# Issuing the shift of an older unit ahead of the scores of the next one

### What does this kernel compute?

```python
x = x + attn_a(layernorm(x))    # causal, one head
x = x + ffn(layernorm(x))
x = x + attn_b(layernorm(x))    # 16 heads of 8, with relative positions: "POS" in the kernel
x = x + ffn(layernorm(x))
x = x + attn_c(layernorm(x))    # 16 heads of 4: "FULL"
x = x + routed(layernorm(x))
x = x + attn_d(layernorm(x))    # 16 heads of 8, keys j <= i and j >= i - 128: "WINDOW"
x = x + routed(layernorm(x))

# the core of attn_c (attn_d is masked and divides by sqrt(8))
energy = jnp.einsum('nqhd,nkhd->nqkh', q, k)
att = jax.nn.softmax(energy / scale, axis=2)
out = jnp.einsum('nqkh,nkhd->nqhd', att, v)
```

### Which lines change?

In FULL and WINDOW, from the third unit on, shift(k-2) is issued ahead of scores(k), and not behind them. The same instructions run on the same data.

```diff
@@ -293,7 +293,10 @@
     for k in range(last + 1):
         scored, many = k < len(units), units[0][0] != "a"
         tight = scored and units[k][0] == POS and k >= 2
+        early = scored and units[k][0] in (FULL, WINDOW) and k >= 2
         split = 2 if scored and units[k][0] in (FULL, WINDOW) and k >= 1 else 1
+        if early:
+            shift(k - 2)
         if scored:
             scores(k, 0)
             if tight:
@@ -302,7 +305,7 @@
             if not tight:
                 colmax(k, 0)
         order.some(due.get(3 * k, []))
-        if 0 <= k - 2 < len(units) and not tight:
+        if 0 <= k - 2 < len(units) and not tight and not early:
             shift(k - 2)
         if many and not scored:
```

### Where does the old version spend its time?

How to read it: one execution, slowest core, us unless ns; L and a number is a source line. 1 busy time by engine, 2 the same in 40 slices (tenths; PEclk the granted TensorE clock), 3 DMA queues, 4 the chain that set the end, 5 groups by cost and what they waited for, 6 DMA issues and landing times.

```text
span 411.2 us, 9802 instructions; the slowest of 8 cores (406.1 to 411.2 us)
## 1 busy us (share of the span) xinstructions
PE 320.1 (78%) x4102; PEld 265.0 (64%) x4102; DVE 243.3 (59%) x648; ACT 150.7 (37%) x348; POOL 48.4 (12%) x53
## 2 busy tenths in 40 slices
PE   0748886579999999897761899899786459997866
PEld 0436775569999998785651677776575346775755
DVE  4694444526545456555342888889356636987535
ACT  1403122004333433334011466656463102555560
POOL 4370100006740400000000000000000100000000
PEclk9985997869999999998896899999999586999998
DMA  7700005671400300000202000000000186000000
GB/s 171 263 1 2 0 21 142 159 181 41 103 4 14 91 3 2 2 2 12 68 1 57 21 3 2 2 2 4 2 0 2 38 153 118 2 4 2 0 2 27
DMA packets 19147, 17.67 MB, mean 43 GB/s; under 512 B 1184, under 2 KB 18080, under 8 KB 18464
## 3 DMA queue, kind: packets, MB, share of 16 engines
q1 hardware_dynamic: 19104, 17.05, 17.5%
HBM read 12.59 MB, written 4.46 MB: 41 GB/s over the span
## 4 chain that ended last, share of the span: by engine, by line
PE 57%; DVE 15%; ACT 10%; DMA 8%; issue 7%; POOL 1%; SPq 1%; POOLq 0%; DVEq 0%; ACTq 0%
PE SB L837 9%; PE MB L939 8%; PE SB L859 7%; PE SB L808 6%; ACT PT L1075 4%; PE SB L820 4%; DVE xn L1277 3%; DMA QH<-q_scratch 3%; DVE MX L1225 3%; ACT sq L1136 2%; PE TB L737 2%; PE TB L849 2%; DMA QO<-slots_q 2%; PE SB L812 2%; PE SB L745 2%
## 5 line engine op out<-in xcount | busy, mean ns | idle before, releaser
L1075 ACT ACTIVATE PT<-SB 128x512 f32<-128x512 f32 x156 | 84.9, 594 | 111.7 <-PE SB L859 111.5
L1225 DVE TENSOR_REDUCE MX<-SB 128x128 bf16<-128x512 f32 (+3 forms) x122 | 100.2, 825 | 23.5 <-PE SB L808 12.5
L1233 DVE TENSOR_REDUCE NM<-TB 128x2 bf16<-128x256 bf16 (+2 forms) x83 | 38.7, 467 | 34.5 <-PE TB L849 34.2
L859 PE MATMUL SB<-negident_b,NM 128*128 128x256 bf16 (+1 forms) x372 | 50.0, 263 | 9.0 <-DVE NM L1233 9.0
L808 PE MATMUL SB<-QO,KO 128*128 128x128 bf16 x368 | 35.2, 230 | 18.6 <-DMA KO<-slots_k 7.7
L837 PE MATMUL SB<-QH,W 128*128 128x128 f32 x320 | 48.9, 291 | 0.0
L720 POOL TENSOR_TENSOR rs<-var,minus_half 128x2 f32<-128x2 f32 x16 | 11.1, 691 | 277.9 <-DVE nhvar L1259 277.9
L808 PEld LDWEIGHTS SB<-QO,KO 128*128 128x128 bf16 x368 | 23.6, 102 | 31.3 <-issue 17.9
L859 PEld LDWEIGHTS SB<-negident_b,NM 128*128 128x128 bf16 x372 | 31.3, 99 | 16.3 <-DVE NM L1233 11.6
L737 PE MATMUL TB<-ident_b 128*128 128x128 bf16 x550 | 37.1, 229 | 5.8 <-POOL rs L720 5.8
L837 PEld LDWEIGHTS SB<-QH,W 128*128 128x128 f32 x320 | 41.5, 195 | 0.0
(11 more groups left out here) (211 smaller groups left out, 405.9 us busy)
## 6 DMA issues: line engine op xcount, KB each, us to landing
QH<-q_scratch SPq DMA_DIRECT2D x4, 1024.0 KB, 8.7
W<-packed_dram SPq DMA_DIRECT2D x1, 1874.0 KB, 16.0
PT<-packed_dram SPq DMA_DIRECT2D x1, 968.5 KB, 8.5
W<-packed_dram SPq DMA_DIRECT2D x1, 932.0 KB, 10.7
slots_k<-K SPq DMA_DIRECT2D x4, 192.0 KB, 4.5
slots_q<-Q SPq DMA_DIRECT2D x4, 192.0 KB, 3.1
KP<-slots_k SPq DMA_DIRECT2D x4, 192.0 KB
QP<-slots_q SPq DMA_DIRECT2D x4, 192.0 KB
```

The costliest lines, as they stand in the source:

```text
L859: ins = pe.matmul(dst, NM[:, r, i:i + 1].broadcast_to([P, P]), negident_b[:, :].unsqueeze(1).broadcast_to([P, reps, P]), start=False, stop ...
L1075: act.activation(probs(a, 2 * it + hg)[:, t, h0:h0 + nh, i0:i0 + ni], slots(a, r)[:, t, :, :], ACT.Exp, scale=8.0 ** -0.5).then_inc(draine ...
L1225: ins = dve.tensor_reduce(dst, src, AX.X, ALU.max)
L1233: dve.tensor_reduce(NM[:, r, 0:q], TB[:, 0:P * q].rearrange("p (q j) -> p q j", q=q), AX.X, ALU.max).then_inc(rowmax_ready, 1)
```

### What were the times without the change?

| | before |
|---|---|
| time, median of 3 runs | 414.37 us (412.98 to 427.94) |
| profiled execution: its time | 413.35 us |
| profiled execution: span of the slowest core (core 1) | 411.2 us |
| PE busy | 320.1 us (78%) |
| DVE busy | 243.3 us (59%) |
| ACT busy | 150.7 us (37%) |
| chain that ended last: PE, DVE, ACT | 57%, 15%, 10% |

### What was expected?

VectorE and TensorE were taken to share the bound, tied by a loop; the change closes a chain per unit. 7.5 us (full) plus 6 us (windowed) gave +13.5 us, less 1 us: 427 us, range 419 to 433.

### What happened to the run time?

The edit cost 5.6% of the run time.

The kernel with the change takes 436.56 us (median of 4 runs, 435.97 to 437.40) against 413.68 us for the kernel before beside it (median of 4 runs). The ratio is 1.0565, with a 95% interval of 1.0522 to 1.0608: slower by 23 us. One of those 4 runs, at 427.94 us, was in a slower state of the chip: it is not in the ratio, and the median of the other three is 412.98 us.

What follows compares the result with a forecast made beforehand.

Steps and rivals of the forecast that it cites:

- the direction: Whole kernel: slower by over 2% at chance 0.77, within 2% at 0.19, faster by over 2% at 0.04.
- The loop's length: Closed chain per unit: about 2.2 us against 1.95 in full attention, 2.9 against 2.34 in windowed attention.
- The starts: First units of both attentions: no separate price, only the general 0.25 us (30 units) and 0.5 us (12 units).
- The stretches with other work: Stretches where other work already held the scores back: 1 us taken off the predicted loss.
- The other side: Row maximum nearly always ready when TensorE reaches the shift: about 407 us in all; no separate chance given.
- the earlier exponentials: Exponentials of both attentions start earlier, but scores waiting for their banks lose that gain to the chain.

### Why the prediction missed: the direction and the loop were right, the starts of the attentions were priced too low

The main cause of the 23 us is a loop that the new order closes. TensorE may issue a unit's scores only behind the shift of the unit two back; that shift waits for a row maximum, and VectorE reduces this only after the column maximum of the scores just issued. In the trace after, shift, scores, column maximum, row maximum and next shift follow one another without slack in 2.17 us, where a unit took 1.95 us in the mean before. At the start of each attention the loop's gaps also hold TensorE at half its clock for longer, and there the loop takes 3.01 us. With the old order put back in the first six units of each attention the kernel took 425.4 us against 436.6; with the new order in four early units of each alone, 421.2 against 413.4. With the new order throughout and TensorE's gaps at the two starts filled by matmuls whose result nobody uses, it took 430.1 us.

Point by point, with core 0's differences between the two traces (before and with the change; units are counted by their exponentials):

- **The loop's length.** Said: 2.13 to 2.2 us a unit in the full attention, 0.25 more than before, and 0.5 more in the windowed. Measured: 2.17 us, 0.22 more a unit (3.3 us over 15), and 0.54 more (3.8 us over 7). Right, and the reason was right too: putting the shift between the halves of the scores shortened the chain-bound unit to 1.95 us. Comparing the loop with the mean unit did no harm here, as 2.17 us is longer than either kind of unit before (1.79 and 2.10 us in turn).
- **The starts.** Said: every one of the 30 units at one price read at the full clock, and the windowed steps around the scores of a single block of keys at nothing; for unit 1 to 5 of the two attentions that comes to 2.0 us (four full units at 0.25 and two windowed ones at 0.5). Measured: 4.0 + 4.5 = 8.5 us. This is the step that failed, "0.25 us more for each of 30 units" together with "0.5 us more for 12 units". TensorE is at a granted clock of 0.50 for the first units of each attention, and the loop leaves it a gap of 0.90 us in each unit of 3.01 us. In the kernel before the mean clock over 224 to 232 us was 0.73, after it was 0.50, so the loop lengthened the very condition that made it long. Filling the gaps with 48 useless matmuls brought 6.5 us back (436.56 to 430.05 us), 5.1 us of it in the two starts by the mean of the eight cores of the two traces; the mean clock over 224 to 232 us rose to 0.69 on core 0. By an estimate from that run's units at the full clock, the low clock is about 5.5 of the 8.5 us. The other 3.0 us are the loop itself, 1.0 more than was priced: around a single block of keys it takes 1.95 us, where these units were 1.53 us apart before once the clock was up. The Trainium skill, page "TensorE: Matmul & The Clock Gate", section "What's actually happening", puts it as "the default state is throttled, and activity releases the throttle"; the run with the filled gaps agrees, with TensorE busy 6.70 us of that stretch of 8 us against 5.19.
- **The stretches with other work.** Said: 1 us off, since other work already held the scores back. Measured: the sign was wrong. Over the last 12 full units the loss was 4.5 us, 0.38 a unit and more than in the steady part, because an addition or a copy of another stage that falls inside the loop lengthens it: one such unit took 2.51 us. In the last four windowed units it was 2.0 us, against 1.5 us priced.
- **The other side.** Said: if the row maximum were nearly always ready at the shift, only the earlier exponentials would count. It never was in the steady stretch: the shift's weight load waited for it in all 16 units, and even behind a weighing of 1.07 us it idled 0.29 us. The scores' waits for the exponentials did go away (5.7 us in the steady stretch before, none listed after), as the prediction said, and bought nothing.

The sum on core 0 is 8.5 + 3.3 + 4.5 + 3.8 + 2.0 = 22.1 us by the rounded parts, against a forecast that comes to 2.0 + 3.75 + 2.75 + 3.5 + 1.5 - 1 = 12.5 us for the same parts (its 30 units at 0.25, its 12 at 0.5, and 1 us off for other work). The starts are 6.5 us of the difference, most of it the clock, and the stretches with other work are 3.25 us.

What stays open: by their times the two partial kernels, with the old order in the first six units and with the new order in four early units alone, add up to 19.8 of 22.9 us. Inside the two pipelines they nearly close, with 13.2 + 9.1 = 22.3 of 22.9 us by the mean of the eight cores. The rest lies in the stretches around them and in which core is the slowest: in the trace with the change core 7 is 6.3 us longer than core 0 (434.7 and 428.4), and 4.8 us of that lie outside the two pipelines. No run isolates why.

### What carries over to other kernels?

Before moving an instruction ahead on an in-order engine, write down what it waits for and follow that back: if the chain comes round to work that the same engine now issues behind it, a loop is closed, and its length, not any engine's load, is the least time of a step. Compare it with each kind of step, not with their mean: steps that were longer before lose next to nothing to it (with the shift between the halves of the scores, 2.10 to 2.16 us against 2.10, while the short ones rose from 1.79 to 1.95). Price each step at the clock of its own stretch: a loop that leaves gaps on TensorE just behind a wait for data can hold the clock low and cost twice (2.17 us a unit at the full clock here, 3.01 at the low one). An earlier start of an engine that the end doesn't wait for (here the exponentials) is worth nothing by itself.

### What did the runs show of the hardware?

- The granted clock can stay at 0.50 without any long idle stretch: in the kernel with the change TensorE stood 0.90 us in each unit of 3.01 us and the mean clock over 224 to 232 us was 0.50 on core 0, while in the old order the mean over the same stretch was 0.73.
- Once at 1.00, gaps of up to 1.0 us ahead of the shift didn't lower it. Window of the kernel after, core 0:

```profile
240.00:260.00 20.00, 15.61 (x271) 12.44 (x264) 15.63 (x33) 11.16 (x23) 0.00 (x0) 1.00 0.01 2
```

TensorE is busy 15.61 of 20 us here, and the clock holds at 1.00 throughout.
- More work can take less time: with 48 matmuls added the kernel took 430.05 us in place of 436.56.
